# A ViT tower with routed experts: the second layer normalisation moves from VectorE to ScalarE

## The edit

VectorE no longer writes the normalised tiles of the second normalisation. It forms the negated product of mean and reciprocal standard deviation for both tiles in one small instruction (`centre_rows`). ScalarE writes each tile as identity of `rstd * h + centre` (`norm2`). In groups 1 to 9 `norm2(g - 1)` stands in ScalarE's program between `copy_prob(g, 1)` and the second half of the key copies; the last two stand behind the loop. The first normalisation is left as it was.

```diff
+            def norm2(n):
+                act.wait_ge(centred, n + 1)
+                if n > 0:
+                    act.wait_ge(xn_turned[1], n)
+                for t in range(TILES):
+                    act.activation(xn[1][:, t, :], h[:, n * TILES + t, :], ACT.Identity, bias=centre[:, t:t + 1],
+                                   scale=rstd[1][:, t:t + 1]).then_inc(xn_ready[1], 1)
...
                 copy_prob(g, 1)
                 if g + 1 < NG:
+                    if 0 < g:
+                        norm2(g - 1)
                     copy_k(g + 1, K_REST)
                     copy_q(g + 1)
...
+            norm2(NG - 2)
             copy_att(NG - 1)
             copy_high2(NG - 2)
+            norm2(NG - 1)
             copy_high2(NG - 1)
...
+            def centre_rows(n):
+                dve.wait_ge(rstd_done[1], n + 1)
+                if n > 0:
+                    dve.wait_ge(xn_ready[1], n * TILES)
+                dve.scalar_tensor_tensor(out=centre[:], in0=mean_var[1][:, :, 0], scalar=-1.0, in1=rstd[1][:],
+                                         op0=ALU.mult, op1=ALU.mult).then_inc(centred, 1)
...
                 shift(g, 2)
                 if g > 0:
-                    norm(g - 1, 1)
+                    centre_rows(g - 1)
                 sums(g, 2)
...
                 aggregate(g - 1, 1)
-                norm(g - 1, 1)
+                centre_rows(g - 1)
                 second_turn_read(g - 1)
                 add_attention(g)
                 moments(g, 1)
                 aggregate(g, 1)
-                norm(g, 1)
+                centre_rows(g)
```

More of the change, by code:

```diff
@@ L150, in vit_layer @@
         eps_sb = sb("eps_sb", [TT, TILES])
+        centre = sb("centre", [TT, TILES])
         xn = [sb(f"xn{i}", [TT, TILES, DIM]) for i in range(2)]
@@ L224, in vit_layer @@
         rstd_done = [sem(f"rstd_done{i}") for i in range(2)]
+        centred = sem("centred")
         xn_ready = [sem(f"xn_ready{i}") for i in range(2)]
@@ L929, in aggregate, with norm @@
                     dve.bn_aggr(mean_var[w][:, t, :], stats[w][:, t, :]).then_inc(aggr_done[w], 1)
-            def norm(n, w):
-                dve.wait_ge(rstd_done[w], n + 1)
+            def norm(n):
+                dve.wait_ge(rstd_done[0], n + 1)
                 if n > 0:
-                    dve.wait_ge(xn_turned[w], n)
+                    dve.wait_ge(xn_turned[0], n)
                 for t in range(TILES):
-                    dve.tensor_scalar(xn[w][:, t, :], h[:, n * TILES + t, :], mean_var[w][:, t, 0:1],
-                                      rstd[w][:, t:t + 1], ALU.subtract, ALU.mult).then_inc(xn_ready[w], 1)
+                    dve.tensor_scalar(xn[0][:, t, :], h[:, n * TILES + t, :], mean_var[0][:, t, 0:1],
+                                      rstd[0][:, t:t + 1], ALU.subtract, ALU.mult).then_inc(xn_ready[0], 1)
+            def centre_rows(n):
[4 more added lines that the diff above has]
+                                         op0=ALU.mult, op1=ALU.mult).then_inc(centred, 1)
             def low_halves(n):
@@ L1004, in group @@
                 copy_v(g, 1)
-                norm(g + 1, 0)
+                norm(g + 1)
                 if g > 0:
@@ L1057, in _ @@
                                              op0=ALU.mult, op1=ALU.add).then_inc(qkv_full, 1)
-            norm(0, 0)
+            norm(0)
             for kc in range(2):
```

## What the kernel has to compute

```python
def _layernorm(x, axis=-1, eps=1e-05):
    m = jnp.mean(x, axis=axis, keepdims=True)
    v = jnp.var(x, axis=axis, keepdims=True)
    return (x - m) / jnp.sqrt(v + eps)
...
    h = _L0_tok_ref(x, L0_tok_W, L0_tok_b, L0_tok_cls_token, L0_tok_pos_table)
    h = h + _L0_attn_ref(_layernorm(h, axis=-1), ...)   # 12 heads, causal, low-rank updates on the weights
    h = h + _L0_ffn_ref(_layernorm(h, axis=-1), ...)    # softmax gate, best 1 of 3 experts, exact GELU
```

## The kernel as it stood

| | before |
|---|---|
| Time, median of 3 runs | 300.08 us (299.2 to 300.29) |
| Profiled execution, its own time | 300.47 us |
| Its span in the profile | 298.4 us |
| TensorE matmul busy | 278.4 us (93%) |
| VectorE busy | 222.1 us (74%) |
| ScalarE busy | 135.8 us (45%) |
| GpSimd busy | 155.1 us (52%) |
| Mean granted TensorE clock | 0.985 |

### Profiler output for the unedited kernel

The page is one execution under the profiler, slowest core; times in us unless marked ns, Lnnn a source line. Parts: engine busy times, 40 slices in busy tenths (PEclk is TensorE's granted clock), DMA queues, the critical chain, the costliest instruction groups (busy, mean ns, idle before and its releaser), DMA issues.

```text
span 298.4 us, 8988 instructions
## 1 busy us (share of the span) xinstructions
PE 278.4 (93%) x3273; PEld 232.6 (78%) x3273; DVE 222.1 (74%) x547; ACT 135.8 (45%) x324; POOL 155.1 (52%) x206
## 2 busy tenths in 40 slices
PE   8999899999999999999999979877989999999990
PEld 2778779898998989898989867643668788888880
DVE  0264839797988979797979795856899887777750
ACT  1023344647464554556464635223665555553310
POOL 0231422717363645555463714220688889898980
PEclk9979999999999999999999997999999999999998
DMA  7698120304030212203000000000022222222221
GB/s 205 222 422 312 43 94 3 114 3 117 2 117 4 70 47 32 87 16 104 23 5 23 2 25 1 23 20 0 12 52 63 70 67 63 61 65 65 63 59 37
DMA packets 13436, 20.99 MB, mean 70 GB/s; under 512 B 4138, under 2 KB 10614, under 8 KB 13138
## 3 DMA queue, kind: packets, MB, share of 16 engines
q1 hardware_dynamic: 10118, 17.66, 18.6%
q0 software_dynamic: 2160, 2.39, 3.4%
q10 hardware_dynamic: 1116, 0.37, 0.6%
HBM read 16.09 MB, written 4.31 MB: 68 GB/s over the span
## 4 chain that ended last, share of the span: by engine, by line
PE 59%; DVE 17%; ACT 11%; issue 6%; DMA 3%; POOL 1%; ACTq 1%; SPq 0%; DVEq 0%; POOLq 0%
PE work_ps L651 14%; PE turn_ps L880 6%; PE att_ps L880 6%; PE work_ps L667 5%; PE score_ps L866 5%; PE work_ps L866 5%; PE work_ps L744 4%; ACT k_x L516 4%; PE work_ps L688 3%; DMA early<-in_x 3%; DVE xs L955 3%; DVE row_max L974 2%; PE att_ps L736 2%; PE work_ps L660 2%; PE turn_ps L720 2%
## 5 line engine op out<-in xcount | busy, mean ns | idle before, releaser
L399 POOL TENSOR_TENSOR prob<-prob,inv_sum 128x444 f32<-128x444 f32 x32 | 29.8, 932 | 75.3 <-DVE inv_sum L991 75.3
L651 PE MATMUL work_ps<-early 128*111 128x192 f32 x264 | 47.5, 330 | 0.7 <-DMA early<-in_x 0.7
L651 PEld LDWEIGHTS work_ps<-early 128*111 128x111 f32 x264 | 42.7, 179 | 1.8 <-DMA early<-in_x 1.7
L521 ACT ACTIVATE prob<-prob 128x444 f32<-128x444 f32 x32 | 18.3, 573 | 52.4 <-DVE prob L979 52.4
L465 POOL DMA_INDIRECT staged<-h_rows,row_i x27 | 34.5, 1278 | 7.0 <-issue 5.7
L1163 DVE TENSOR_TENSOR early<-hid,early 128x333 f16<-128x333 f32 x54 | 33.5, 621 | 1.9
L1161 DVE CAST early<-hid 128x333 f16<-128x333 f32 x54 | 21.8, 403 | 11.7 <-ACT hid L618 10.7
L688 PE MATMUL work_ps<-qkv_hl,xn_room 128*128 128x192 f16 x320 | 30.0, 246 | 0.2 <-DVE v_bd L964 0.2
L688 PEld LDWEIGHTS work_ps<-qkv_hl,xn_room 128*128 128x128 f16 x320 | 26.1, 98 | 1.5 <-DVE v_bd L964 0.4
L667 PE MATMUL work_ps<-xn_room,qkv_hl 128*128 128x222 f16 x220 | 26.6, 269 | 0.0
L880 PE MATMUL turn_ps<-w_hl,early 128*128 x252 | 25.8, 246 | 0.8 <-DVE early L1163 0.8
(11 more groups left out here) (124 smaller groups left out, 526.8 us busy)
## 6 DMA issues: line engine op xcount, KB each, us to landing
early<-in_x SPq DMA_DIRECT2D x10, 666.0 KB, 4.3
out<-staged SPq DMA_DIRECT2D x78, 30.0 KB
staged<-in_w SPq DMA_DIRECT2D x1, 2304.0 KB
staged<-in_w SPq DMA_DIRECT2D x1, 1728.0 KB
h_rows<-h SPq DMA_DIRECT2D x10, 144.0 KB
early<-in_x SPq DMA_DIRECT2D x2, 333.0 KB, 7.0
early<-in_tok_w SPq DMA_DIRECT2D x2, 288.0 KB, 4.6
early<-in_w_in SPq DMA_DIRECT2D x1, 576.0 KB
```

What stands on the lines that cost most here:

```text
L399: pool.tensor_tensor(pr, pr, inv_sum[i % 2][:].unsqueeze(2).broadcast_to([128, HEADS, TOK]), ALU.mult).then_inc(prob_ready, 1)
L651: mm = pe.matmul(work_ps[2][0:TT, t * DIM:(t + 1) * DIM], x_sb[n % 2][:, k, t * TT:(t + 1) * TT], tok_w_sb[:, k, :], start=(k == 0), stop= ...
```

## Forecast, written ahead of the run

The prediction took ScalarE to bound each group's end, with the new pair on its chain. Losses of 6.0 us (groups 1 to 8), 0.3 us (group 9) and 0.5 us (behind the loop) sum to 6.8 us: 306.5 us, range 303.8 to 308.8.

## Measured

The kernel now needs 3.1% more time.

The changed kernel takes 309.17 us (median of 4 runs, 308.44 to 313.33; kernel before in the same comparison 299.64 us). The ratio is 1.0312 with a 95% interval of 1.0276 to 1.0348: slower, and by more than the range of the prediction (303.8 to 308.8 us) allowed. The profiled execution took 309.79 us, its span is 308.0 us.

The account below looks back on a forecast made before the run.

Parts of the forecast that it names:

- VectorE's relief: Each group, before VectorE's idle time: 1.66 us taken off VectorE only becomes longer waiting for ScalarE, so nothing is gained.
- The one way to no loss that the prediction named: Groups: VectorE's earlier finish frees scores and shift from waiting for ScalarE; about 299.5 us; chance of within 0.5% 0.06.
- The pair's size: Groups 1 to 8, between probability copy and key copies: two 192-column ScalarE instructions add 0.75 us each group, 6.0 us.
- slack between TensorE and ScalarE: Across the summed loss of 6.8 us: some tenths of a us may be hidden between these two engines.
- Group 9: The last group in the loop: ScalarE has some gaps there, so the added loss was put at 0.3 us.
- Behind the loop: Last two normalisations: small VectorE instruction, handover and ScalarE pair replace a 0.75 us VectorE pair; 0.25 us each, 0.5 us.
- The small instruction: Each group, on VectorE, replacing its 1.66 us of work: ready well before ScalarE comes to it; no size given.

## Afterwards

### Why the prediction was right in direction and too low in size

**The main cause, shown.** In each group there is a stretch in which ScalarE works without a gap from the keys to the copy of the turned tiles, and TensorE's next scores and VectorE's next shift stand behind it. The two instructions that write the normalised tiles were put into it: 0.88 us on the chain, and the period of a group went from 15.90 to 16.77 us, 6.95 us over eight periods. Two ScalarE instructions of the same size that nobody reads, put into the same place with VectorE left as before, gave the same 16.77 us and 308.09 us. The same normalisation on ScalarE in an earlier place, where ScalarE was idle, with the bias from GpSimd, the split of the expert weights moved to the next group's beginning and the last two normalisations left on VectorE, gave 15.90 us a period and 300.01 us (ratio 0.9998, 0.9966 to 1.0031). So it is the place in ScalarE's order, not the engine, that cost the time.

**VectorE's relief is worth nothing: right.** The prediction said that the 1.66 us taken from VectorE lie ahead of its idle time and come back as waiting. In the changed kernel the relief was only 0.38 us, since the small instruction that replaces the pair took 1.28 us. VectorE's wait for ScalarE's last copy grew from 1.40 to 2.65 us: 0.38 us of the growth is the relief and 0.87 us is the longer period. With the unread pair, where VectorE was spared nothing, this wait was 2.26 us. In the 300.01 us kernel, where VectorE has no such work at all in groups 1 to 9, the time was that of before. The one way to no loss that the prediction named, VectorE's earlier finish hiding the pair, did not come about: the shift went on waiting for ScalarE's last copy.

**The pair's size: too low.** The prediction took 0.75 us for two instructions of 192 columns, scaled down from key copies of 222 columns that take 0.85 us on the chain. It took 0.88 us, and 6.95 us instead of 6.0 us over eight groups. No slack between TensorE and ScalarE, for which the prediction allowed some tenths, took any of it up: 0.88 us on the chain lengthened the period by 0.87 us.

Scaling by columns shrinks also the part of an instruction that does not depend on them. ScalarE's instructions that scale the expert weights take 667 ns with 576 columns and 548 ns with 432, 0.83 ns a column; by an estimate from these rows, 30 columns fewer save 0.05 us on two instructions and the pair would take 0.80 us. The pair took 0.08 us more than that: in the changed kernel's trace the median ScalarE instruction of the new kind lasts 542 ns with 192 columns, the mean key copy 529 ns with 222. The key copies read PSUM and the new pair reads SBUF, which may be the reason; no run changes the memory alone, and the key copies also use 96 partitions where the pair uses 111. The Trainium skill, page "Perfetto Trace Analysis", section "Optimizing Scalar/DVE Operations", gives an access overhead of about 93 ns for ScalarE on SBUF and about 51 ns on PSUM. The trace agrees with its direction: fewer columns, and yet the longer instruction.

**Group 9: the pair as priced, the keys late.** Put at 0.3 us because ScalarE has gaps there; the group took 0.85 us longer in the changed kernel, 0.39 us with the unread pair and 1.08 us with the loop changed and the tail as before. Only part of it is the pair. TensorE's clock is about 0.90 in that group in every kernel, but how much of the slow stretch falls on the matmuls that make the keys differs: the first ten take 1.56 us in the kernel before, 1.70 us with the unread pair and 2.03 us in the changed kernel. ScalarE's first key copy begins 7.55 us into the group in the kernel before, and in the three kernels, in the order named, 0.60, 0.14 and 0.84 us later. What is left of the loss in each of them, 0.24 to 0.25 us, is the pair. What the prediction lacked is the late keys.

**Behind the loop: the step that missed most.** The prediction gave 0.25 us for each of the last two normalisations, 0.5 us in all. From the tenth projection to the first expert matmul the profile shows 21.02 us before and 23.06 us after, 2.04 us more. The handover through VectorE's bias to ScalarE is 0.49 + 0.42 = 0.91 us of it, as a VectorE pair of 0.67 to 0.75 us gave way to 0.16 us on VectorE and 0.98 us on ScalarE behind it; the other 1.13 us, for which the prediction had no term, is TensorE at a granted clock of 0.51, half speed (1.2 of 2.4 GHz), while it turned the last tiles and ran the fillers that the logits stand behind: 3.03 us up to the logits, where the kernel before took 1.88 us at 1.00. TensorE had been idle for 1.93 us just before, against 1.40 us in the kernel before. With only the tail changed the kernel took 302.55 us against 299.73 us (ratio 1.0077, 1.0040 to 1.0114), more than the 0.5 us of the prediction; the handover was 0.93 us there as well.

What stays open is when the clock falls. With the tail alone changed TensorE's idle time was 1.94 us and the last turn ran at full speed; the clock fell later, to 0.90 between logits and experts. With the loop changed and the tail as before it fell to 0.81 there, 9.02 us instead of 7.39 us, though nothing in that stretch had been changed. Part of the difference between 309.17 us and the predicted 306.5 us is thus a clock that these runs do not tie to one instruction. It is enough to decide on which side of the predicted upper bound, 308.8 us, an execution falls: two executions of the changed kernel took 308.44 and 308.54 us at mean granted clocks of 0.989 and 0.984, and the profiled one took 309.79 us at 0.979.

**The small instruction: ready in time, but not small.** The prediction said that VectorE's bias would be ready well before ScalarE comes to it. It was, by 1.84 us (121.03 against 122.87 us), but it lasted 1.28 us instead of the 0.16 us that it takes behind the loop. It cost nothing where the change put it; moved ahead of the third shift, it stalled for 2.12 us and the kernel took 313.84 us.

### What to carry to other kernels

Before moving work to an engine that is busy for 45% of the span, look in which stretch it lands: here 0.88 us cost 0.87 us a group in ScalarE's gapless stretch and nothing some 3.5 us earlier. An inert instruction of the same size in the same place is a cheap way to price a place, since it carries neither the dependence nor the relief. Price an instruction from rows of its own kind, with the same source memory where there are any, and count each extra hand from engine to engine where nothing overlaps it.

### What the runs showed of the hardware

A VectorE instruction on 111 x 2 elements with two SBUF inputs took 0.16 us with GpSimd idle, 0.16 us beside a GpSimd memset, 1.28 us beside a GpSimd copy and 2.12 us across a GpSimd product and that copy, ending with the copy each time (121.03 against 121.01 us, and 121.24 against 121.24 us). VectorE's normalising pair in the kernel before is delayed in the same way, 1.66 us beside the copy and 0.66 to 0.75 us elsewhere. The Trainium skill, page "SBUF — State Buffer", section "Who interferes with whom", says that a VectorE instruction with two SBUF inputs contends with a GpSimd instruction that reads SBUF, and not with one that only writes it; by the page's section "Summary: rules for kernel authors" the second to issue is fully blocked until the first has finished. The traces agree, and the instruction of 2.12 us did not get in between two GpSimd instructions in a row. ScalarE's normalising instructions were untouched: in the 300.01 us kernel, where a pair ran beside a GpSimd product (115.31 to 116.24 us), all 18 lasted 532 to 547 ns.
